# Second attention takes its expert rows group by group, and ScalarE spreads the spline tables

## The diff under test

The gather block at the end of the expert stage is gone. In the second attention GpSimd gathers the rows of one group at a time into a ring of three buffers (unit 0 is the class tile, unit u is group u - 1), and works out the norm's scale of each unit. DVE adds a unit's rows with their weights and takes its mean and variance three groups ahead of the group that ends. ScalarE takes over the copy of the class columns, the copy of the values out of PSUM, and the spreading of the spline tables, now as 48 activations with a mask column as scale, three a group. The group loops are unrolled. The index and weight tiles move out of the expert stage. The core of the diff:

```diff
-        with ExitStack() as last:
-            picked = last.enter_context(nc.sbuf_tensor("ex_picked", [P, PICKS, TILES, D], F32))
-            s_back = [last.enter_context(nc.semaphore(f"ex_picked_loaded{n}")) for n in range(3)]
-            block = last.enter_context(nc.Block())
-
-            @block.gpsimd
-            def _(pool):
-                for n in range(3):
-                    for t in range(n * CUT, (n + 1) * CUT):
-                        for k in range(PICKS):
-                            pool.indirect_dma_start(out=picked[:, k, t, :], out_offset=None, in_=picked_y,
-                                                    in_offset=bass.IndirectOffsetOnAxis(ap=dest_u[:, k, t:t + 1], axis=0))\
-                                .then_inc(s_back[n], 16)
-
-            @block.vector
-            def _(dve):
-                ch = Chain(dve, s_ychain, s_turns)
-                for n in range(3):
-                    now = range(n * CUT, (n + 1) * CUT)
-                    dve.wait_ge(s_back[n], 16 * PICKS * CUT)
-                    for k, weight in ((0, w1), (1, w2)):
-                        for t in now:
-                            ch.mark(dve.scalar_tensor_tensor(out=resid[:, t, :], in0=picked[:, k, t, :],
-                                                             scalar=weight[:, t:t + 1], in1=resid[:, t, :],
-                                                             op0=ALU.mult, op1=ALU.add))
-                        ch.sync()
-                    tile_statistics(ch, stats, resid, now)
-                ch.sync()
-
-
...
         EACH = SPLINES // GROUPS
-        mean, var, veps, root, rstd, t0, t1 = (
-            sb(f"at_{n}", [P, TILES]) for n in ("mean", "var", "veps", "root", "rstd", "t0", "t1"))
+        _, picked_y = routed
+        dest_u, w1, w2 = picks
+
+        RINGS = 3
+        got = [sb(f"at_got{z}", [P, PICKS, GT, D]) for z in range(RINGS)]
+        unit_stats = sb("at_unit_stats", [P, GT, 6])
+        mv = sb("at_mv", [P, GT, 2])
+        minus_half = sb("at_minus_half", [P, GT])
+        veps, newton, rstd = (sb(f"at_{n}", [P, GT]) for n in ("veps", "newton", "rstd"))
         xs = sb("at_xs", [P, GT, D])
-        warm = sb("at_warm", [P, 1])
         xT_cls = sb("at_xT_cls", [P, IMAGES, CLS])
         xT = sb("at_xT", [P, GROUP, SEQ])
         qT = sb("at_qT", [P, GROUP, SEQ])
...
+        def unit_tiles(u):
+            return [PTILES] if u == 0 else [(u - 1) * GT + t for t in range(GT)]
...
+        def gathered(u):
+
+            return 16 * PICKS * sum(len(unit_tiles(n)) for n in range(u % RINGS, u + 1, RINGS))
+
         @block.gpsimd
         def _(pool):
-            pool.wait_ge(s_xT, 1)
-            with pool.Fori(0, GROUPS) as g:
-                pool.wait_ge(s_v_ps, g + 1)
-                pool.tensor_copy(xT[:, :, 0:CLS], xT_cls[:, ds(g * GROUP, GROUP), :]).then_inc(s_xc, 1)
-                for k in range(EACH):
-                    spread_table(pool, parts, unit_mask, tables, g * EACH + k, s_spread)
+            ch = Chain(pool, s_pool, s_turns)
+
+            def gather(u):
+                z = u % RINGS
+                if u >= RINGS:
+                    pool.wait_ge(s_stats, u - RINGS + 1)
+                for n, t in enumerate(unit_tiles(u)):
+                    for k in range(PICKS):
+                        pool.indirect_dma_start(out=got[z][:, k, n, :], out_offset=None, in_=picked_y,
+                                                in_offset=bass.IndirectOffsetOnAxis(ap=dest_u[:, k, t:t + 1], axis=0))\
+                            .then_inc(s_got[z], 16)
+
+            def norm_scale(u):
+                pool.wait_ge(s_stats, u + 1)
+                rsqrt_steps(pool, ch, mv[:, :, 1], minus_half[:], veps[:], newton[:], rstd[:]).then_inc(s_rstd, 1)
+
+            gather(0)
+            gather(1)
+            pool.memset(minus_half[:], -0.5).then_inc(s_const, 1)
+            pool.wait_ge(s_const, 1)
+            gather(2)
+            for u in range(GROUPS + 1):
+                norm_scale(u)
+                if u + 3 <= GROUPS:
+                    gather(u + 3)
 
         @block.vector
         def _(dve):
             ch = Chain(dve, s_dve, s_turns)
-            ch.step(norm_statistics(dve, ch, stats, mean[:], var[:], (t0[:], t1[:])))
-            rstd_steps(dve, ch, var[:], veps[:], root[:], t0[:], rstd[:], s_veps, s_root, 1).then_inc(s_rstd, 1)
-            dve.wait_ge(s_rstd, 1)
-
-            def normalise(slot, tile):
-                return dve.tensor_scalar(xs[:, slot, :], resid[:, tile, :], mean[:, ds(tile, 1)], rstd[:, ds(tile, 1)],
+
+            def add_picked(u):
+                tiles = unit_tiles(u)
+                z = u % RINGS
+                dve.wait_ge(s_got[z], gathered(u))
+                for k, weight in ((0, w1), (1, w2)):
+                    for n, t in enumerate(tiles):
+                        ch.mark(dve.scalar_tensor_tensor(out=resid[:, t, :], in0=got[z][:, k, n, :],
+                                                         scalar=weight[:, t:t + 1], in1=resid[:, t, :],
+                                                         op0=ALU.mult, op1=ALU.add))
+                    ch.sync()
+                for n in range(GT):
+                    ch.mark(dve.bn_stats(unit_stats[:, n, :], resid[:, tiles[n % len(tiles)], :]))
+                ch.sync()
+                for n in range(GT - 1):
+                    ch.mark(dve.bn_aggr(mv[:, n, :], unit_stats[:, n, :]))
+                ch.sync()
+                dve.bn_aggr(mv[:, GT - 1, :], unit_stats[:, GT - 1, :]).then_inc(s_stats, 1)
+
+            def normalise(n, tile):
+                return dve.tensor_scalar(xs[:, n, :], resid[:, tile, :], mv[:, n, 0:1], rstd[:, n:n + 1],
                                          ALU.subtract, ALU.mult)
 
             def normalise_group(g):
-
+                dve.wait_ge(s_rstd, g + 2)
                 dve.wait_ge(s_xT_ps, g + 1)
                 for t in range(GT - 1):
                     ch.mark(normalise(t, g * GT + t))
...
-            def keep_values(g):
-                dve.wait_ge(s_v_ps, g + 2)
-                dve.tensor_copy(v[0:SEQ],
-                                ps_v[0:SEQ, :].rearrange("p (i d) -> p i d", i=GROUP)).then_inc(s_v, 1)
-
             def wide(x):
                 return x[0:SEQ, :, None].to_broadcast([SEQ, GROUP, SEQ])
 
-            def softmax(g):
-
+            def shift(g):
                 dve.wait_ge(s_s, g + 1)
                 ch.step(dve.tensor_reduce(top[0:SEQ, :], images(ps_s, SEQ), AX_X, ALU.max))
                 dve.tensor_tensor(probs[0:SEQ], images(ps_s, SEQ), wide(top), ALU.subtract).then_inc(s_sub, 1)
+
+            def divide(g):
                 dve.wait_ge(s_e, g + 1)
                 ch.step(dve.tensor_reduce(rsum[0:SEQ, :], probs[0:SEQ], AX_X, ALU.add))
                 ch.step(dve.reciprocal(rsum[0:SEQ, :], rsum[0:SEQ, :]))
                 dve.tensor_tensor(probs[0:SEQ], probs[0:SEQ], wide(rsum), ALU.mult).then_inc(s_p, 1)
 
-            def group(g, more, second):
-
-                if second:
+            def group(g):
+                if g + 2 < GROUPS:
                     normalise_group(g + 2)
-                if more:
-                    softmax(g + 1)
-
-                now = ds(g * EACH, EACH)
+                if g + 1 < GROUPS:
+                    shift(g + 1)
+                if g + 3 < GROUPS:
+                    add_picked(g + 4)
+                if g + 1 < GROUPS:
+                    divide(g + 1)
+                now = slice(g * EACH, (g + 1) * EACH)
                 ch.mark(dve.tensor_reduce(wd_sum[:, now], wd[:, now, :], AX_X, ALU.add))
                 dve.wait_ge(s_o, g + 1)
-                if more:
-                    keep_values(g + 1)
-                tiles = resid[:, ds(g * GT, GT), :]
+                tiles = resid[:, g * GT:(g + 1) * GT, :]
                 dve.tensor_tensor(tiles, tiles, ps_o[:, 0:GT * D].rearrange("p (t d) -> p t d", t=GT),
                                   ALU.add).then_inc(s_h, 1)
                 dve.wait_ge(s_h, g + 2)
                 dve.sem_inc(s_turns, 1)
                 tile_statistics(ch, stats, resid, [g * GT + t for t in range(GT)])
 
+            add_picked(0)
+            dve.wait_ge(s_rstd, 1)
             normalise(0, PTILES).then_inc(s_xs, 1)
+            add_picked(1)
             normalise_group(0)
-            keep_values(0)
+            add_picked(2)
             normalise_group(1)
-            softmax(0)
+            add_picked(3)
+            shift(0)
+            divide(0)
             dve.wait_ge(s_wd, 16)
-            with dve.Fori(0, LAST - 1) as g:
-                ch.enter(g, 1 + GT + 3 + GT - 1)
-                group(g, True, True)
-                ch.leave(LAST - 1)
-            group(LAST - 1, True, False)
-            group(LAST, False, False)
+            for g in range(GROUPS):
+                group(g)
             dve.wait_ge(s_rows, 16 * CLS)
```

(107 more changed lines are left out.)

## The program it belongs to

```python
h = tokens(x) * pos_embed                       # 64 images, 64 patches + class token
h = concat(cls_tok, h)                          # (64, 66, 128)
h = h + attention_8_heads(layernorm(h))
# mixture of experts: top 2 of 8, each token
y = einsum('bteh,edh->bted', silu(h1) * h2, fc2_w) + fc2_b
h = h + einsum('bted,bte->btd', y, cw)          # weighted rows of the two picked experts
# second attention: one head of 128
q, k, v = split(layernorm(h) @ w_qkv, 3)
h = h + softmax(q @ k.T * 128 ** -0.5) @ v
# spline layer: each token picks one of 64 tiles from the signs of its norm and of Wd.mean
hn = sigmoid(xn @ Wd[tile].T)
h = h + (base[idx] + slope[idx] * local_pos) @ Wu[tile].T * scale[tile]
```

## Where the time went without the edit

| | before |
|---|---|
| median of 3 runs | 1305.39 us (1301.06 to 1306.68) |
| profiled execution | 1304.55 us, span 1302.8 us |
| PE busy | 834.9 us (64%) |
| DVE busy | 728.3 us (56%) |
| ACT busy | 369.2 us (28%) |
| POOL busy | 567.4 us (44%) |

### One profiled run, no edit

How to read it: one execution, slowest core, us unless ns; L and a number is a source line. 1 busy time by engine, 2 the same in 40 slices (tenths; PEclk the granted TensorE clock), 3 DMA queues, 4 the chain that set the end, 5 groups by cost and what they waited for, 6 DMA issues and landing times. The chain is left out here.

```text
span 1302.8 us, 26801 instructions
## 1 busy us (share of the span) xinstructions
PE 834.9 (64%) x8334; PEld 654.8 (50%) x8334; DVE 728.3 (56%) x1571; ACT 369.2 (28%) x867; POOL 567.4 (44%) x826
## 2 busy tenths in 40 slices
PE   5999999998673589960019894432036877778610
PEld 5777777777452478960016552210035665656410
DVE  1656566575547467742246675772026777777621
ACT  0333333333332233420013331620012333333310
POOL 2333332333212687737749994504602222222135
PEclk9999999999555599985558886555555555555555
DMA  6333333331050353341240000000158999999823
GB/s 240 118 132 121 111 111 111 119 138 38 1 180 1 98 168 82 90 64 53 52 153 1 0 0 3 0 1 28 50 135 180 230 227 231 233 223 238 198 62 97
DMA packets 109772, 140.75 MB, mean 108 GB/s; under 512 B 12464, under 2 KB 97504, under 8 KB 100896
## 3 DMA queue, kind: packets, MB, share of 16 engines
q1 hardware_dynamic: 83008, 84.62, 21.4%
q10 hardware_dynamic: 19936, 41.69, 14.0%
q0 software_dynamic: 6784, 13.91, 4.6%
HBM read 117.56 MB, written 22.54 MB: 108 GB/s over the span
## 5 line engine op out<-in xcount | busy, mean ns | idle before, releaser
L460 PE MATMUL pa_tokens<-pa_w_patch,pa_x 128*128 128x128 f32 x1216 | 171.3, 286 | 12.8 <-DMA pa_x<-in_x_tail 12.8
L1929 POOL COPY bl_table<-tables 128x384 uint32 x132 | 72.7, 592 | 211.1 <-PE bl_ps_looked_up L2138 208.7
L460 PEld LDWEIGHTS pa_tokens<-pa_w_patch,pa_x 128*128 128x128 f32 x1216 | 148.3, 193 | 26.6 <-issue 22.4
L254 POOL TENSOR_TENSOR pa_probs<-pa_probs,pa_rsum 66x528 f32<-66x528 f32 x64 | 69.1, 1080 | 113.5 <-DVE pa_rsum L346 113.5
L1440 POOL TENSOR_TENSOR tables<-tables_parts,unit_mask 128x256 f32 x192 | 114.1, 628 | 0.0
L2097 PE MATMUL bl_ps_x<-ident,bl_x 128*128 128x128 f32 x66 | 22.6, 446 | 115.5 <-DMA bl_x<-x_rows 115.5
L978 POOL DMA_INDIRECT ex_xring<-xn_rows,ex_from_row x80 | 81.9, 1024 | 29.5 <-issue 20.3
L1974 DVE TENSOR_REDUCE bl_looked<-bl_ps_looked_up 128x128 f32<-128x384 f32 x132 | 72.6, 554 | 24.6 <-PE bl_ps_looked_up L2138 23.2
L2138 PEld LDWEIGHTS bl_ps_looked_up<-bl_table,bl_hot 128*64 128x64 bf16 x2112 | 61.3, 155 | 43.7 <-DVE bl_hot L1968 23.4
L2138 PE MATMUL bl_ps_looked_up<-bl_table,bl_hot 128*64 128x48 bf16 x2112 | 69.2, 229 | 21.7 <-DVE bl_hot L1968 21.7
L1119 POOL DMA_INDIRECT ex_picked<-picked_y,ex_dest_row x66 | 63.1, 956 | 37.9 <-issue 19.8
(11 more groups left out here) (336 smaller groups left out, 2002.4 us busy)
## 6 DMA issues: line engine op xcount, KB each, us to landing
pa_x<-in_x SPq DMA_DIRECT2D x32, 1152.0 KB, 5.0
bl_cells<-cells ACTq DMA_DIRECT2D x33, 1024.0 KB, 7.6
bl_wu<-in_spline_wu SPq DMA_DIRECT2D x132, 65.0 KB, 2.5
bl_wd<-in_spline_wd SPq DMA_DIRECT2D x132, 64.0 KB, 5.0
picked_y<-ex_yring SPq DMA_DIRECT2D x40, 128.0 KB, 1.8
x_rows<-ex_zeros SPq DMA_DIRECT2D x1, 4224.0 KB, 16.1
bl_x<-x_rows SPq DMA_DIRECT2D x33, 128.0 KB, 6.2
y_rows<-bl_y ACTq DMA_DIRECT2D x33, 128.0 KB, 3.4
```

Of the source, the lines that this page charges most:

```text
L254: pool.tensor_tensor(probs[i][0:SEQ], probs[i][0:SEQ], rsum[0:SEQ, i, :, None].to_broadcast([SEQ, HEADS, SEQ]), ALU.mult).then_inc(s_p, 1)
L460: mm = nc.tensor.matmul(ps_tok[:, t * D:(t + 1) * D], x_patch[t][:, c, :], w_patch[:, c, :], start=(c == 0), stop=(c == PC - 1))
L1929: pool.tensor_copy(table[b][z][:].rearrange("p q n c -> p (q n c)").bitcast(U32), tables[:, ts[b]].rearrange("p q n c u -> p (q n c u)").b ...
```

## Measured

Run time went up by 6.3%.

The changed kernel took 1385.87 us (median of 4 runs, 1383.97 to 1388.49) against 1304.82 us for the kernel before (4 runs): a ratio of 1.063, with a 95% interval of 1.0595 to 1.0657. It is slower by 81 us. The profiled execution has a span of 1382.3 us.

A forecast was written before the change was run, and what follows sets the result against it. GpSimd was taken as the bound: ten gathers to 591 us, norm 3 at about 617, sixteen groups of 7.8 us to about 742 instead of 798.4; 56 saved, 3 given back, 1305.4 - 53 = 1252 us, range 1238 to 1274.

The forecast's parts named there:

- The size of the spread: Second attention, ScalarE: three table spreads a group, estimated at 1.0 to 1.2 us each.
- The rival named: ScalarE's strided bfloat16 writes at 3 us each stretch a group over 12 us, about 1320 us in all; slower 0.03.
- GpSimd, with four gathers and a norm, stays the bound at about 7.8 us a group: Attention groups: gathers 5.0 us and norm scaling 2.2 us, with waits 7.5 to 8 us, set the period on GpSimd.
- norm 3: Norm step on GpSimd, scaled at about 617 us; sixteen groups of 7.8 us follow it.
- The overlap of gathers and attention is worth about 56 us: Gathers joined with attention: last residual add at about 742 us instead of 798.4, some 56 us saved.
- The 3 us given back for weight loads beside the first gathers: Start of the joined stage: weight loads now beside the first gathers cost about 3 us of the saving.
- All behind the attention is unchanged: Everything after the attention's last add was to take the same time as before.

## Afterwards

### Why the prediction was wrong

The forecast was 1252 us, 53 us faster; the kernel took 1386 us, 81 us slower.

The main cause is the duration of ScalarE's spread. It writes 1024 two-byte results that stand alone, two of them 16 bytes apart and the next two 96 bytes on, and takes 4.98 us. Three a group put 14.9 us into a queue of 16.9 us that never pauses, and the attention's groups, 7.2 us before, take that long. With the results written side by side and all else kept (the tables are then in the wrong order), the spread took 1.14 us and the kernel 1239.3 us, 0.948 of the kernel before. With the write's dimensions kept and only each two results put next to each other, a spread took 1.57 us, so the cost lies in the lone, spaced results and not in the shape of the pattern.

Step by step:

- **The size of the spread: wrong, and the step that failed.** The forecast put each of ScalarE's three spreads a group at 1.0 to 1.2 us and named no row for it. The nearest row of the kernel before, 880 packed bfloat16 results in 1028 ns (below), gives that by the number of elements alone. The changed kernel measured 4.98 us. The estimate was good for a packed write, which took 1.14 us. The Trainium skill, "ScalarE: Activation LUTs", section "What ACT_TABLE_LOAD costs", gives about 280 ns + 0.833 ns an element for an ACTIVATE with a pointer operand, an estimate of 1.13 us for 1024. The packed run agrees. What was missing is that the destination index `[:, now, :, n, :, u]` takes one place in eight of a bfloat16 tile.

```profile
L878 ACT ACTIVATE ex_holds<-ex_at_column,ex_part_no 128x880 bf16<-128x880 bf16 x6 | 6.2, 1028 | 23.0 <-DVE ex_at_column L841 23.0
```

- **The rival named: right in kind, too small in price and far too small in chance.** The prediction did say that strided bfloat16 writes could stretch a group, put 3 us on them for 1320 us, and gave slower 0.03. The trace has 4.98 us a spread and 16.9 us a group. The reading error was to price an operation from rows of another write pattern and then to treat the sum as nearly certain.
- **GpSimd, with four gathers and a norm, stays the bound at about 7.8 us a group: false for the change, true once the spread is cheap.** In the changed kernel GpSimd was busy 34 us of 100. With packed writes its norm steps were 7.8 us apart while it still gathered, 5.3 us of four gathers and 2.5 us of norm, and the fourth norm (norm 3, from which the forecast counts sixteen groups) was scaled at 617.7 us, forecast 617.
- **The overlap of gathers and attention is worth about 56 us: right once the spread is cheap, and a little small.** With packed writes the last group's add came at 734.5 us; forecast 742, before 798.4. The 3 us given back for weight loads beside the first gathers were not seen: the gathers were issued 1.25 us apart as before. And the last groups, which have no gathers beside them, took 6.1 us by the norm steps instead of the 7.8 us they were given. The time was 1239 us where the sum said 1252.
- **All behind the attention is unchanged: right.** The class rows' add, which closes the stage, came 82 us later, and the time grew by 81; behind it 497 us remain instead of 500.
- **A point that the prediction left out: the overlap wins nothing while the spreads stay on GpSimd.** With the spreads put back on GpSimd behind each group's gathers the kernel took 1338.9 us, 1.025 of before: its groups take 14.8 us, the sum of both loads in one queue. The stage before paid 7.2 us a group and 82 us of gathers once.

TensorE's granted clock is an effect here. As a share of 2.4 GHz its mean over the attention was 0.85 before, 0.55 in the changed kernel, where TensorE stopped several times a group for ScalarE's copies, and 0.80 with packed writes. So the changed kernel's attention ran mostly at the lower of the two levels, 1.2 GHz. There TensorE was busy 60 us of 100, so the lower level did not set the period; ScalarE, busy all 100, did.

### What to carry to other kernels

When work moves to another engine, price the new instruction by a row with the same write pattern and type, not only the same engine and element count. If no such row exists, its price is the largest uncertainty of the sum, and the chance of the other outcome has to show it. Read the destination's index for what is innermost: here the loop over the mask column outside and the packed index fixed turned packed writes into single two-byte results 16 bytes or more apart. And look at what a long background operation stands ahead of in its queue. In the middle of the stage its load alone set the period, 16.9 us. At the end the last short copy stood behind two spreads, and the stage closed 9.5 us after the last group's add instead of 4.8.

### What the runs showed of the hardware

- ScalarE's write of 1024 bfloat16 results to SBUF took 1.14 us packed, 1.45 us at a step of 4 bytes, 2.6 us at 8, 4.8 us at 16 and 4.6 us at 32; float32 at 16 bytes took 2.1 us; packed bfloat16 pairs, each 96 bytes from the next, 1.57 us for the same 1024. The Trainium skill, "SBUF — State Buffer", section "Door 1: The DMA port swizzle (why `[64,N]` ≈ `[32,N]`)", says that SBUF has lines of 16 bytes and that each access to a new line pays. The growth up to 16 bytes (1.45, 2.6, 4.8 us) and the halt beyond (4.6) agree. Its sentence that one can stride 8 bfloat16 or 4 float32 "for free" does not: those two steps took 4.8 and 2.1 us, against 1.14 us for packed bfloat16. Why a two-byte result costs more than twice a four-byte one at the same 16 bytes is left open.
- The instruction behind a spread with the 16-byte step is recorded longer too: the copy of the transposed probabilities took 0.72 us behind one and 0.35 us behind a packed one, its start overlapping the spread's end.
- GpSimd wrote the same results in packed runs of 16, with the mask broadcast, in 0.63 us for 256 elements: 2.45 ns each, slower than ScalarE packed (1.1 ns) and twice as fast as ScalarE at the 16-byte step (4.9 ns).
